# First output units take the state's product directly; the last unit is scaled on VectorE alone; prologue and drain reordered

## The edit

Units 0, 1 and 2 get the bias row and the state's product by their own matmuls (`state_direct0` to `state_direct2`); the identity matmuls start at unit 3, and the copies of the sum move behind the first two residuals on VectorE. Units 14, 15 and 17 have one or two more tiles scaled on VectorE, so that unit 17, the last, is scaled there alone; for units 14 and 16 VectorE forms the scale's bias, for unit 17 no one does. Two waits of one engine on another or on itself are dropped (`keep_rv` on the retention matmul, `cell_state0` on the product before it), others move to other places. The written-out prologue and drain are put in another order on all engines; the loop bodies keep theirs. Most of that reordering is left out here; the start of TensorE's prologue is shown as an example.

```diff
-ON_DVE = [0, 1] + [n % 2 for n in range(len(UNITS) - 4)] + [1, 1]
+ON_DVE = [n % 2 for n in range(len(UNITS) - 4)] + [1, 2, 1, 2]
+BY_DVE = [14, 16]
+BY_POOL = [n for n in range(len(UNITS) - 1) if n not in BY_DVE]
...
                 if ON_DVE[n]:
                     sp.wait_ge(f_o, sum(1 for m in ON_DVE[:n + 1] if m))
-                sp.wait_ge(f_oa, n + 1)
+                sp.wait_ge(f_oa, sum(1 for m, u in zip(ON_DVE[:n + 1], UNITS) if m < u[1]))
                 at = t0 % GT * D
                 sp.dma_start(out[t0 // GT, :, at:at + k * D], x2_all[:, t0 * D:(t0 + k) * D]).then_inc(stored[n % 2], 16)
...
+                pe.wait_ge(bo_in, 16)
                 tokens(1)
+                pe.matmul(tiles(OUT_Z[1], 1), ones_row[:], each_tile(bo_row[:], 1), start=False, stop=False, skip_group_check=True)
 
             def tokens2():
 
+                pe.wait_ge(bo_in, 16)
                 tokens(2)
+                pe.matmul(tiles(OUT_Z[2], 2), ones_row[:], each_tile(bo_row[:], 2), start=False, stop=False, skip_group_check=True)
...
-            def state_direct():
+            def state_direct0():
 
                 pe.wait_ge(state3_v, NB)
                 pe.matmul(tiles(OUT_Z[0], 0), state2[:].rearrange("p a b -> p (a b)"), each_tile(out_u[:], 0),
+                          start=False, stop=True, skip_group_check=True).then_inc(f_z, 1)
+
+            def state_direct1():
+
+                pe.matmul(tiles(OUT_Z[1], 1), state2[:].rearrange("p a b -> p (a b)"), each_tile(out_u[:], 1),
+                          start=False, stop=True, skip_group_check=True).then_inc(f_z, 1)
+
+            def state_direct2():
+
+                pe.matmul(tiles(OUT_Z[2], 2), state2[:].rearrange("p a b -> p (a b)"), each_tile(out_u[:], 2),
                           start=False, stop=True, skip_group_check=True).then_inc(f_z, 1)
 
             def state_sum():
...
             project_z1(0)
-            keep_warm(GATE[:, 0:4 * P], 7)
-            pe.wait_ge(exp0k_a, 1)
-            project_z0(1)
+            keep_warm(GATE[:, 0:4 * P], 8)
             pe.wait_ge(bias1_v, 1)
             turn_features0(0)
+            project_z0(1)
             turn_features1(0)
+            attention_scores0(0)
             keep_warm(GATE[:, 0:4 * P], 1)
-            attention_scores0(0)
             attention_scores1(0)
-            project_z1(1)
+            keep_warm(GATE[:, 0:4 * P], 3)
             attend0(0)
             attend1(0)
             project_vqk0(1)
-            keep_warm(GATE[:, 0:4 * P], 4)
+            project_z1(1)
+            keep_warm(GATE[:, 0:4 * P], 1)
             pe.wait_ge(u10_v, 1)
             project_vqk1(1)
             beta_part()
...
             tokens2()
-            keep_warm(bank[2][:], 2)
             step2_cand(31)
             step2_gates(31)
             tokens0()
             keep_warm(bank[2][:], 2)
             step3_cand(31)
             step3_gates(31)
+            tokens1()
             out_bias_row()
-            tokens1()
-            state_direct()
+            state_direct0()
+            state_direct1()
+            state_direct2()
             state_sum()
+            tokens3()
             tokens4()
-            tokens3()
 
             def state_part(n):
 
@@ -1240,7 +1260,7 @@
 
             pe.wait_ge(f_hi, 1)
             pe.wait_ge(f_lo, 1)
-            for n in range(1, 5):
+            for n in range(3, 5):
...
                 act.wait_ge(v_mm, b + 1)
-                if live(b - 1):
-                    act.wait_ge(rout_mm, b)
                 act.activation(rv[:].rearrange("p t d -> p (t d)"), V[:, 0:BT], ACT.Copy).then_inc(rv_a, 1)
...
-                act.wait_ge(f_nb, n + 1)
+                if ON_DVE[n] == k:
+                    return
+                if n in BY_POOL:
+                    act.wait_ge(f_nb, BY_POOL.index(n) + 1)
+                else:
+                    act.wait_ge(f_nbv, BY_DVE.index(n) + 1)
                 for t in range(t0 + ON_DVE[n], t0 + k):
                     ins = act.activation(tile(t), tile(t), ACT.Identity, bias=e_nb[:, t:t + 1], scale=e_rs[:, t:t + 1])
                 ins.then_inc(f_oa, 1)
...
-            dve.wait_ge(f_add_mm, 1)
-            dve.tensor_copy(add_hi[:], bank[2][:, 0:D]).then_inc(f_hi, 1)
-            dve.wait_ge(f_hi, 1)
-            dve.tensor_tensor(add_lo[:], bank[2][:, 0:D], add_hi[:].bitcast(F32), ALU.subtract).then_inc(f_lo, 1)
+            def sum_high():
+
+                dve.wait_ge(f_add_mm, 1)
+                dve.tensor_copy(add_hi[:], bank[2][:, 0:D]).then_inc(f_hi, 1)
+
+            def sum_low():
+
+                dve.wait_ge(f_hi, 1)
+                dve.tensor_tensor(add_lo[:], bank[2][:, 0:D], add_hi[:].bitcast(F32), ALU.subtract).then_inc(f_lo, 1)
+
             dve.wait_ge(x2all_p, NB)
...
+            def scale_bias(n):
+
+                t0, k = UNITS[n]
+                if n in BY_DVE:
+                    dve.wait_ge(f_rs, n + 1)
+                    dve.scalar_tensor_tensor(e_nb[:, t0:t0 + k], e_mv[:, t0:t0 + k, 0], -1.0, e_rs[:, t0:t0 + k],
+                                             ALU.mult, ALU.mult).then_inc(f_nbv, 1)
...
             for n in range(len(UNITS)):
                 residual(n)
+                if n == 1:
+                    sum_high()
                 if n >= 1:
                     moments(n - 1)
                 if n >= 3:
                     scaled(n - 3)
                 summed(n)
+                if n == 1:
+                    sum_low()
+                if n >= 2:
+                    scale_bias(n - 2)
             moments(len(UNITS) - 1)
             for n in range(len(UNITS) - 3, len(UNITS)):
+                if n > len(UNITS) - 3:
+                    scale_bias(n)
                 scaled(n)
...
                 pool.tensor_tensor(e_ve[:, r], e_mv[:, r, 1], ln_eps[:, 1, 0:k], ALU.add).then_inc(f_ve, 1)
-                pool.tensor_tensor(e_nm[:, r], zeros[:, 0:k], e_mv[:, r, 0], ALU.subtract)
+                if n in BY_POOL:
+                    pool.tensor_tensor(e_nm[:, r], zeros[:, 0:k], e_mv[:, r, 0], ALU.subtract)
                 pool.wait_ge(f_ve, n + 1)
                 pool.tensor_tensor(e_rs[:, r], e_ve[:, r], minus_half[:, 0:k], ALU.pow).then_inc(f_rs, 1)
-                pool.wait_ge(f_rs, n + 1)
-                pool.tensor_tensor(e_nb[:, r], e_nm[:, r], e_rs[:, r], ALU.mult).then_inc(f_nb, 1)
+                if n in BY_POOL:
+                    pool.wait_ge(f_rs, n + 1)
+                    pool.tensor_tensor(e_nb[:, r], e_nm[:, r], e_rs[:, r], ALU.mult).then_inc(f_nb, 1)
 
             for n in range(len(UNITS)):
```

More of the change, by code:

```diff
@@ L1021, in _ @@
             project_vqk1(29)
+            pe.wait_ge(x1T_a, 27)
+            turn_x2(25)
             step3_cand(24)
@@ L1126, in _ @@
             step1_gates(27)
+            pe.wait_ge(nlo_v, 31)
+            retained_values(29)
             keys(29)
@@ L1605, in _ @@
             features1_q(4)
-            x_high(5)
             tanh_in0(0)
             features1_k(4)
+            tanh_forget0(0)
             tanh_cand0(0)
-            tanh_forget0(0)
+            ctx_high(2)
             n_high(3)
+            x_high(5)
+            keep_features1(4)
+            tanh_in1(0)
+            tanh_cand1(0)
             keep_features0(4)
-            keep_features1(4)
-            tanh_cand1(0)
-            keep_rv(2)
-            tanh_in1(0)
             tanh_forget1(0)
             keep_keys(2)
+            relu01(3)
+            keep_rv(2)
             tanh_in2(0)
+            ctx_high(3)
             tanh_cand2(0)
             tanh_forget2(0)
+            keep_x1T(2)
             x1_high(2)
-            relu01(3)
-            keep_x1T(2)
+            squares0(5)
+            relu23(3)
+            tanh_cand3(0)
             keep_values0(5)
-            squares0(5)
-            tanh_cand3(0)
-            relu23(3)
             x2_high(1)
+            tanh_in3(0)
             keep_x2T(1)
-            ctx_high(3)
-            tanh_in3(0)
             tanh_forget3(0)
+            keep_values1(5)
+            squares1(5)
             features0_q(5)
-            squares1(5)
-            keep_values1(5)
             features0_k(5)
+            features1_q(5)
             tanh_cand0(1)
-            features1_q(5)
             tanh_in0(1)
@@ L1785, in _ @@
             keep_keys(28)
+            relu01(29)
+            keep_rv(28)
+            tanh_cand2(26)
             ctx_high(29)
             tanh_in2(26)
-            tanh_cand2(26)
-            keep_rv(28)
-            relu01(29)
+            keep_x1T(28)
             tanh_forget2(26)
+            x1_high(28)
+            keep_values0(31)
             squares0(31)
-            keep_values0(31)
-            x1_high(28)
+            relu23(29)
+            x2_high(27)
             tanh_cand3(26)
-            keep_x1T(28)
-            relu23(29)
+            keep_x2T(27)
             tanh_in3(26)
-            keep_x2T(27)
-            x2_high(27)
             tanh_forget3(26)
```

(60 more changed lines are left out.)

668 lines of the change are left out of this document (327 added, 341 removed).

## The computation

```python
x = layernorm(x + linear_attention_with_mlp(x, ...))       # random features, causal, inner layernorm, W1, relu, W2
x = layernorm(x + retention(q=x, k=ctx, v=ctx, Wq, Wk, Wv))
# the recurrent layer, per token position b, over T steps of sequences
def step(c, xt):
    ft = sigmoid(xt @ wf.T + c @ uf.T + bf)
    it = sigmoid(xt @ wi.T + c @ ui.T + bi)
    gt = tanh(xt @ wc.T + c @ uc.T + bc)
    return ft * c + it * gt, None
c_final, _ = lax.scan(step, c0, x)
h = tanh(einsum('tbi,oi->tbo', x, wo) + c_final @ uo.T + bo)
x = layernorm(x + h)
```

## Baseline

| what | value |
|---|---|
| median of 3 runs | 554.77 us (552.9 to 557.71) |
| profiled execution, its own time | 553.09 us |
| its span in the trace | 551.3 us |
| TensorE, VectorE, ScalarE, GpSimd busy | 96%, 84%, 80%, 58% |
| TensorE busy from 100 to 400 us | 300.00 of 300 us |
| TensorE busy from 0 to 40 us | 36.27 of 40 us |
| TensorE busy from 480 to 520 us | 38.89 of 40 us |
| VectorE, ScalarE, TensorE busy from 520 to 536 us | 16.00, 15.19, 15.23 of 16 us |

### Its profile

How to read it: one execution, slowest core, us unless ns; L and a number is a source line. 1 busy time by engine, 2 the same in 40 slices (tenths; PEclk the granted TensorE clock), 3 DMA queues, 4 the chain that set the end, 5 groups by cost and what they waited for, 6 DMA issues and landing times.

```text
span 551.3 us, 13946 instructions
## 1 busy us (share of the span) xinstructions
PE 530.3 (96%) x4123; PEld 498.2 (90%) x4123; DVE 462.0 (84%) x1846; ACT 440.8 (80%) x1395; POOL 322.2 (58%) x592
## 2 busy tenths in 40 slices
PE   7999999999999999999999999999999999999980
PEld 5789999999999999999999999999999999987870
DVE  4689898888888888888889888888889889864696
ACT  5587788888888888888888888888878887764497
POOL 1156566566666666556566666565655666671386
PEclk9999999999999999999999999999999999999995
DMA  5111111110111111111110111110101010100034
GB/s 200 40 32 56 40 40 30 39 30 18 38 38 38 38 38 38 38 38 29 38 31 17 38 38 29 38 48 29 49 23 48 21 40 11 39 2 2 11 144 153
DMA packets 21636, 23.49 MB, mean 43 GB/s; under 512 B 2401, under 2 KB 19426, under 8 KB 21474
## 3 DMA queue, kind: packets, MB, share of 16 engines
q1 hardware_dynamic: 21602, 23.08, 13.7%
HBM read 18.88 MB, written 4.19 MB: 42 GB/s over the span
## 4 chain that ended last, share of the span: by engine, by line
PE 89%; ACT 4%; DVE 3%; DMA 1%; POOL 1%; issue 1%; SPq 0%; POOLq 0%; DVEq 0%
PE gate_banks L407 14%; PE bank L401 8%; PE bank L402 8%; PE bank L403 8%; PE bank L684 5%; PE bank L650 5%; PE gate_banks L667 4%; PE banks L576 3%; PE banks L535 3%; PE banks L543 3%; PE banks L583 3%; PE bank L702 3%; PE banks L694 3%; PE banks L550 3%; PE bank L412 3%; PE bank L514 2%
## 5 line engine op out<-in xcount | busy, mean ns | idle before, releaser
L407 PE MATMUL gate_banks<-state,gate_u 128*128 128x64 f32 x768 | 101.4, 266 | 0.5 <-DVE state L2112 0.3
L407 PEld LDWEIGHTS gate_banks<-state,gate_u 128*128 128x128 f32 x768 | 97.3, 191 | 3.4 <-DVE state L2112 1.1
L2889 POOL TENSOR_TENSOR x_lo<-x1T,x_hi 128x256 fp32r<-128x256 f32 x32 | 23.6, 737 | 40.4 <-ACT x1T L1351 35.8
L1954 DVE TENSOR_SCALAR x<-bank,mv,rstd 128x128 f32<-128x128 f32 x128 | 44.1, 401 | 1.8 <-POOL rstd L2877 0.9
L401 PE MATMUL bank<-sw_hi,x_lo 128*128 128x512 f32 x96 | 41.1, 428 | 0.4 <-ACT feat L1432 0.4
L2901 POOL TENSOR_TENSOR x_lo<-x2T_all,x_hi 128x256 fp32r<-128x256 f32 x32 | 23.6, 736 | 29.3 <-ACT x_hi L1381 28.3
L401 PE MATMUL bank<-n_hi,sw_lo 128*128 128x256 f32 x128 | 39.1, 305 | 0.0
L402 PE MATMUL bank<-sw_lo,x_hi 128*128 128x512 f32 x96 | 37.9, 394 | 0.0
L403 PE MATMUL bank<-sw_hi,x_hi 128*128 128x512 f32 x96 | 37.7, 393 | 0.0
L403 PE MATMUL bank<-n_hi,sw_hi 128*128 128x256 f32 x128 | 35.8, 280 | 0.0
L402 PE MATMUL bank<-n_lo,sw_hi 128*128 128x256 f32 x128 | 35.7, 279 | 0.0
(11 more groups left out here) (219 smaller groups left out, 1977.2 us busy)
## 6 DMA issues: line engine op xcount, KB each, us to landing
xT<-x_cols SPq DMA_DIRECT2D x32, 128.0 KB, 2.2
x_attn<-x_rows SPq DMA_DIRECT2D x32, 128.0 KB, 2.0
x_mlp<-x_rows SPq DMA_DIRECT2D x32, 128.0 KB, 2.1
ctxT<-ctx_cols SPq DMA_DIRECT2D x32, 128.0 KB, 2.0
out<-x_all SPq DMA_DIRECT2D x14, 256.0 KB, 2.0
wts<-weights SPq DMA_DIRECT2D x1, 1285.0 KB, 7.5
out<-x_all SPq DMA_DIRECT2D x4, 128.0 KB, 1.7
con<-consts SPq DMA_DIRECT2D x1, 320.0 KB, 4.9
```

The lines of the kernel that those rows point to most:

```text
L407: return pe.matmul(gate(g, k), gate_u[:, g, :], state[:], start=False, stop=True, skip_group_check=True)
L1954: ins = dve.tensor_scalar(dst[:, t, :], src[t] if isinstance(src, list) else src[:, t, :], mv[n][:, t, 0:1], rstd[n][:, t:t + 1], ALU.subt ...
L2889: pool.tensor_tensor(x1_lo[:], x1T[:], x1_hi[:].bitcast(F32), ALU.subtract).then_inc(x1lo_p, 1)
```

## Expected

The prediction let reordering win only where TensorE waits or runs dummies; 0.5 + 0.9 us in the epilogue, plus a few tenths either way from prologue and drain, made about 1.5 of 554.77 us: 553.2 us, 8 in 10 between 549.5 and 556.5.

## Measured

The kernel needs nearly the same time, 0.47% more.

| | before | after |
|---|---|---|
| median | 555.01 us (20 runs) | 557.63 us (20 runs) |
| ratio after / before, 95% interval | | 1.0047 (1.003 to 1.0064) |
| profiled execution, its own time | 553.09 us | 556.94 us |
| its span in the trace | 551.3 us | 555.1 us |

A forecast was written before the change was run, and what follows sets the result against it.

The forecast's parts named there:

- a few tenths either way: Prologue and drain together: the reordering was expected to add or take a few tenths of a us.
- from about 40 to 480 us TensorE has no gap to fill: Premise: reordering can win only in the first 40 us, the last blocks' serial recurrence and the epilogue.
- between 1 us won and 0.5 us lost: Prologue: range expected from thirteen dummy matmuls in place of twelve, at about 0.25 us each.
- The count of dummy matmuls: Prologue: dummies cost about 0.25 us each, and the rewritten piece has thirteen in place of twelve.
- the removed dummies: Drain: two dummies go, but they fill a wait for the state, so their 0.71 us is not won.
- 1.4 us was forecast: Epilogue: 0.5 us before the scaling at 522.97 plus 0.9 us at the end.
- The wait for the identity matmuls: Epilogue start: second tanh waited 1.88 us, could start some 1.5 us earlier; about 0.5 us counted as won.
- 0.9 had been counted: End of epilogue: GpSimd's chain shortens by about 0.9 us without the negated mean and the bias for three units.
- The other side: Written-out blocks: TensorE waits at one or two more recurrence stages, some 4 us, 557 us; slower by over 1%: 0.06.

## Review

### Why the prediction of a small gain was wrong

**The main cause.** The reordering of the prologue and the drain, for which the prediction allowed a few tenths either way, cost 3.3 us, and the epilogue's gain is smaller than that. With the new epilogue alone on the old order the kernel took 554.35 us, 0.9988 of before (0.9972 to 1.0003); with the whole change 557.63 us, 1.0047 (1.003 to 1.0064). The traces put the 3.3 us at 1.78 us in the prologue and 1.58 us in the drain, and nothing in the loop (300.41 us before, 300.40 after).

**The step that failed: "from about 40 to 480 us TensorE has no gap to fill, so the reordering can only win where TensorE waits".** The premise came from the busy time from 100 to 400 us, 300.00 of 300 us, and in the loop it held. But the loop is not the whole of 40 to 480 us: the rewritten prologue reaches to about 85 us and the rewritten drain begins at about 385, so some 45 us ahead of the loop and 95 us behind it were both nearly full and put in a new order. The conclusion also confused no gap to fill with no gap to open. Where TensorE is full, an order can win little, but it can lose: from 40 to 50 us TensorE was busy 10.00 of 10 us before and 8.73 after. And from block 22's gate matmuls to block 31's, where the old order took 119.52 and 119.55 us in two kernels, the new one took 121.21. The estimate should have had a loss there as its likeliest sign.

**Prologue: between 1 us won and 0.5 us lost was forecast; 1.64 us was lost.** The count of dummy matmuls was the wrong quantity. What mattered was the order on VectorE, which is busy over 9.4 of 10 us from 40 to 50 us in both kernels: the new order put two one-time operations (the first state, the gates' bias) ahead of block 2's chain, VectorE reached its denominators late, and TensorE stood 1.21 us at the projection of block 3. With these two operations moved behind the chain that wait shrank to 0.21 us, but the prologue became only 0.41 us shorter: they then stood ahead of block 3's chain, and a wait of 0.40 us followed there. With the whole prologue of before put back, 1.36 of the 1.64 us were gone. So the new order is the cause, the two operations are a part of it, and about 1.2 us comes back in other waits or lies in other places, which no run isolated.

**Drain: a few tenths either way were forecast; 2.25 us was lost, of three kinds.**
- 0.67 us by the direct products' share of the recurrence: with the new epilogue alone, on the old order, the drain was longer by that. The prediction let the removed dummies be free, since they fill a wait, but it did not price what took their place. The bias row of unit 2 takes 1.05 us between two steps of block 31 where 0.60 us of dummies stood; that step starts 2.09 us after the output matmuls ahead of it instead of 1.47. With that bias row moved behind the last step (and two other things put back), the recurrence behind block 31's gate matmuls took 9.67 us, against 10.15 without the move and 9.60 before.
- 0.67 us by the order of the loads: the residual load of block 26 came to stand behind a load that waited for GpSimd, and VectorE waited 0.81 us for it. With that one load moved ahead of the two loads it had come behind, the wait was gone and the drain 0.67 us shorter.
- About 0.9 us (2.25 - 0.67 - 0.67) is left. It arises between the gate matmuls of blocks 24 and 27, where the changed kernel loses 1.1 us, with that load moved as well. What does it, the order of the engines or of the other loads, stays open. TensorE's listed idle time in the drain did not grow (1.34 us before, 1.27 after); so the pauses must be short ones that are counted as busy.

**Epilogue: 1.4 us was forecast; 1.26 us was won.** This part held, in its mechanism too. The wait for the identity matmuls did not vanish, it moved to unit 3 (1.88 us before, 1.89 us after), much as the prediction said when it counted only 0.5 us of it; 0.61 us was won up to unit 2's scaling. About 0.6 us came at the end, where 0.9 had been counted: GpSimd's chain became 0.42 us shorter and the last scaling behind the inverse root 0.16 us. Against the 0.67 us on the recurrence, the net gain was about 0.5 us, too little for the times to show: with the new epilogue alone the ratio's interval holds 1.

**The other side was named, at the right size, with too small a chance.** The prediction's way to a slower kernel was the new order leaving TensorE waiting at one or two more stages, some 4 us, 557 us. The size was right, 3.3 us; the place only in part, since what the recurrence itself lost is the bias row's 0.6 us, and the rest lies in the prologue and between blocks 22 and 27. It got no weight in the likeliest case, and the range ended at 556.5 us.

### What to carry to other kernels

Before a reordering is priced, ask on which engine each moved operation lands and how full that engine is just there: on a saturated schedule a new order has mostly waits to open, and one-time work moved ahead of a chain on the engine that feeds the next matmul can hold it up (here 1.44 us of such work opened a wait of 1.21 us, and moving it away won 0.41 us of the whole). SyncE issued its loads in the order of its list, so that list has to follow the order in which the buffers come free on all engines; change one engine's order and the old list may hold up a load that it did not hold up before. Compare two reordered kernels by the distances between the same matmuls in both traces: the page's shares did not move by more than a point, and TensorE's idle time in the drain not at all, while the distances showed a loss of 1.7 us there and repeat to about 0.1 us where the code is the same.

### What the runs showed of the hardware

**A tiny operation took as long as its neighbour on GpSimd.** The gates' bias, 128x2 elements on VectorE, took 0.40 us in the kernel before and 0.75 us in the changed one, from 39.62 to 40.37, while a GpSimd operation ran from 39.60 to 40.35; the 128x64 scaling of the state ahead of it took 0.80 us beside a GpSimd operation of 0.74, against 0.65 in before. The 0.40 us are not free of it either: in all eight traces the bias ends 0.02 to 0.03 us after a GpSimd operation beside it (in before at 47.23, after one that ended at 47.20). With the prologue of before put back, the scaling of the state met the last 0.09 us of one and took 0.25 us. The Trainium skill ("SBUF — State Buffer", section "SBUF: two separate sides") describes a port pair that VectorE, in its two-port modes, and GpSimd share as an exclusive lock held for a whole instruction. The traces agree with it in that the small operation ends when its neighbour does; no run here took the GpSimd operation away.

**The clock can fall late in the recurrence.** In the changed kernel's own trace the windows view for TensorE (granted clock behind the busy time) shows the 2.4 GHz level around the first state product:

```profile
520.00:525.00 5.00, 5.00 (x34) 1.00 0.01 3
```

With the old prologue put back, the granted clock stood at 0.50 from 517 to 527 us in the execution that was profiled, and that execution took 562.01 us against a median of 556.61. The first state product then took 1.22 us for two matmuls in place of 0.70. TensorE had been listed busy 6.00 of 6 us from 511 to 517, so an idle engine was not what came before it. Of the 20 executions of the changed kernel two took 562 us (562.01 and 562.46), and their mean granted clock was 0.98, where the execution that was profiled had 0.991. Of the 74 executions of the six kernels with the drain in its new order eight took 562 us or more; of the 12 with the new epilogue alone, which has the same bias rows, none took over 557.11. Twelve are too few to clear the bias rows, and no run tried them by themselves.

**The start is not the same from run to run.** The last matmul group of the first projections began between 8.99 and 12.01 us in eight traces, with TensorE's instructions in the same order up to there. The record of the granted clock in each trace begins with the 2.4 GHz level, at 4.59, 4.80 and 4.91 us in the three traces with the earliest marks (9.24, 9.33, 8.99), at 9.08 to 9.31 us in the three with marks from 10.37 to 10.54, and at 12.08 and 12.31 us in the two with the latest (12.01, 11.82). Where it came late the matmuls kept their slow duration for longer: one of 128x512 took 0.63 us at 8.47 in the changed kernel's trace (mark at 10.42) and 0.40 us at 7.36 in the trace with the one load moved (mark at 8.99). The Trainium skill ("TensorE: Matmul & The Clock Gate", Part 1: The HAM clock gate) says that the point where the clock rises differs from run to run of the same kernel; these traces agree. It is noise of up to 3 us in a single trace, more than the difference that was to be explained, and a reason to measure from a mark behind it.
